# First attention of a two-attention, two-mixture-of-experts block: straight scores of two heads issued between the turned scores of two others

## The diff under test

For each unit there are now two phases on TensorE. Phase 0 makes the turned scores of heads 0 and 1 of this unit, and between them, term by term, the straight scores of heads 2 and 3 of the next unit; phase 1 the turned scores of heads 2 and 3 and the straight ones of heads 0 and 1 of the next unit. Row maxima are taken for a pair of heads at a time: four reductions a unit where two were. The wait for the copied maxima stands behind the three terms of a phase. `query2` (`second`) goes ahead of phase 0 and the projection (`project`) between the phases; steps of `close` other than `value` go ahead of the value product. The orders of ScalarE, GpSimd and VectorE are rearranged to match.

```diff
-        in_cycles = itertools.chain(*zip(self.project, self.second, self.close))
+        in_cycles = itertools.chain(*zip(self.second, self.project, self.close))
@@ GpSimd, attention_a
-                    if plan.project[unit]:
-                        start_rope(plan.project[unit])
                     mask(m, unit, 0)
                     if u % 2 == 0 and unit // 2 + 1 < NCH * G:
                         key_low(unit // 2 + 1)
+                    if plan.project[unit]:
+                        start_rope(plan.project[unit])
                     mask(m, unit, 1)
@@ VectorE
+            def pair_max(m, unit, pair):
+                dve.wait_ge(m["s_ready"], 2 * unit + pair + 1)
+                banks, cols = slice(2 - 2 * pair, 4 - 2 * pair), slice((2 - 2 * pair) * L, (4 - 2 * pair) * L, L)
+                v.tensor_reduce(M[:, 0, cols], PS[:, banks, 0:P], AX, ALU.max, negate=True)
+                ins = v.tensor_reduce(M[:, 1, cols], PS[:, banks, P:3 * P], AX, ALU.max, negate=True)
+                if pair == 1:
+                    ins.then_inc(m["max_ready"], 1)
@@ VectorE, attention_a
                     if unit + 1 < NCH * UNITS:
-                        row_max(m, unit + 1, 0)
+                        pair_max(m, unit + 1, 0)
                     if plan.second[unit]:
                         query_low(unit // 2 + 1)
+                    if unit + 1 < NCH * UNITS:
+                        pair_max(m, unit + 1, 1)
                     if plan.close[unit]:
                         closing(m, w, plan.close[unit], True)
@@ ScalarE, attention_a
                     copy_max(unit)
+                    if plan.second[unit]:
+                        step(plan.second[unit])
+                    exponent(m, unit, 0)
                     if plan.project[unit]:
                         step(plan.project[unit])
-                    if plan.second[unit]:
-                        step(plan.second[unit])
+                    if u % 2 == 0 and unit // 2 + 1 < NCH * G:
+                        key_high(unit // 2 + 1)
                     if unit % G == 1 and unit // G:
                         copy_o(m, unit // G - 1)
-                    exponent(m, unit, 0)
-                    if u % 2 == 0 and unit // 2 + 1 < NCH * G:
-                        key_high(unit // 2 + 1)
+                    exponent(m, unit, 1)
                     if normal_a(unit):
                         ...
                     if plan.close[unit]:
                         step(plan.close[unit])
-                    exponent(m, unit, 1)
@@ TensorE, attention_a: scores and turned_scores go, phase comes
+                def phase(unit, pair, next_unit):
+                    turned, straight = [(2 * pair + h, 4 + h) for h in range(2)], [(2 - 2 * pair + h, 2 - 2 * pair + h) for h in range(2)]
+                    ...
+                    if ni is not None and pair == 0:
+                        pe.wait_ge(m["queries_ready"], ni + 1)
+                        pe.wait_ge(m["keys_ready"], ni + 1)
+                    if unit >= 0 and unit + pair:
+                        pe.wait_ge(m["exp_done"], 2 * unit + pair)
+                    for term, (q, k, kt, qt) in enumerate(((q_h, k_h, k_h, q_h), (q_l, k_h, k_l, q_h), (q_h, k_l, k_h, q_l))):
+                        if ni is not None:
+                            for j, at in straight:
+                                t_.matmul(bank[at][:, P:3 * P], q[rows[j], ni % 3, nb, P:S], k[rows[j], ni % 3, nb, :], start=False, stop=False, ...)
+                        if unit >= 0:
+                            for j, at in turned:
+                                t_.matmul(bank[at][:, 0:S], kt[rows[j], i3, b_, 0:P], qt[rows[j], i3, b_, :], start=(term == 0), stop=False, ...)
+                        if ni is not None:
+                            for j, at in straight:
+                                ins = t_.matmul(bank[at][:, 0:P], q[rows[j], ni % 3, nb, 0:P], k[rows[j], ni % 3, nb, 0:P], start=False, stop=(term == 2), ...)
+                            if term == 2:
+                                ins.then_inc(m["s_ready"], 1)
+                        if unit >= 0:
+                            for j, at in turned:
+                                t_.matmul(bank[at][:, S:S + P], kt[rows[j], i3, b_, P:S], qt[rows[j], i3, b_, P:S], start=False, stop=False, ...)
+                    if unit >= 0:
+                        pe.wait_ge(m["mt_copied"], unit + 1)
+                        ...                      # the two products with sel_r for each turned head, as before
@@ TensorE, the loop over units
                     turn_max(m, unit)
                     if unit + 1 < end:
                         causal((2, 3))
-                    then, first = plan.second[unit], plan.project[unit]
-                    if first:
-                        step(first)
-                    elif then:
-                        step(then)
+                    if plan.second[unit]:
+                        step(plan.second[unit])
+                    phase(unit, 0, unit + 1)
+                    if plan.project[unit]:
+                        step(plan.project[unit])
                     if unit + 1 < end:
-                        pe.wait_ge(m["mt_copied"], unit + 1)
                         causal((0, 1))
-                        scores(unit + 1)
-                    if first and then:
-                        step(then)
-                    turned_scores(unit, 0)
+                    phase(unit, 1, unit + 1)
+                    close = plan.close[unit]
+                    if close and close.kind != "value":
+                        step(close)
                     if unit:
                         value_product(unit - 1)
-                    if plan.close[unit]:
-                        step(plan.close[unit])
-                    turned_scores(unit, 1)
+                    if close and close.kind == "value":
+                        step(close)
```

More of the change, by code:

```diff
@@ L874, in attention_a @@
                 query_low(0)
-                row_max(m, 0, 0)
+                pair_max(m, 0, 0)
+                pair_max(m, 0, 1)
                 for unit in range(NCH * UNITS):
@@ L1400, in step @@
                         common(m, w, plan, s, norm_b(s.c) if s.kind == "prep" else gate_norm_b(s.c), range(4))
-                def scores(unit):
+                def phase(unit, pair, next_unit):
+                    turned, straight = [(2 * pair + h, 4 + h) for h in range(2)], [(2 - 2 * pair + h, 2 - 2 * pair + h) for h in range(2)]
+                    rows = [slice(j * L, (j + 1) * L) for j in range(G)]
                     i, b_ = divmod(unit, 2)
                     i3 = i % 3
[L1406 to L1421, removed]
-                        pe.wait_ge(m["exp_done"], 2 * unit + pair)
[L1423 to L1429, removed]
-                    pe.wait_ge(m["mt_copied"], unit + 1)
[L1431 to L1437, removed]
@@ new lines, in phase @@
+                    ni, nb = divmod(next_unit, 2) if next_unit < NCH * UNITS else (None, None)
+                    if ni is not None and pair == 0:
+                        pe.wait_ge(m["queries_ready"], ni + 1)
+                        pe.wait_ge(m["keys_ready"], ni + 1)
+                    if unit >= 0 and unit + pair:
+                        pe.wait_ge(m["exp_done"], 2 * unit + pair)
+                    for term, (q, k, kt, qt) in enumerate(((q_h, k_h, k_h, q_h), (q_l, k_h, k_l, q_h), (q_h, k_l, k_h, q_l))):
+                        if ni is not None:
+                            for j, at in straight:
+                                t_.matmul(bank[at][:, P:3 * P], q[rows[j], ni % 3, nb, P:S], k[rows[j], ni % 3, nb, :], start=False, stop=False, skip_group_check=True)
+                        if unit >= 0:
+                            for j, at in turned:
+                                t_.matmul(bank[at][:, 0:S], kt[rows[j], i3, b_, 0:P], qt[rows[j], i3, b_, :], start=(term == 0), stop=False, skip_group_check=True)
+                        if ni is not None:
+                            for j, at in straight:
+                                ins = t_.matmul(bank[at][:, 0:P], q[rows[j], ni % 3, nb, 0:P], k[rows[j], ni % 3, nb, 0:P], start=False, stop=(term == 2), skip_group_check=True)
+                            if term == 2:
+                                ins.then_inc(m["s_ready"], 1)
+                        if unit >= 0:
+                            for j, at in turned:
+                                t_.matmul(bank[at][:, S:S + P], kt[rows[j], i3, b_, P:S], qt[rows[j], i3, b_, P:S], start=False, stop=False, skip_group_check=True)
@@ new lines, in phase @@
+                    if unit >= 0:
+                        pe.wait_ge(m["mt_copied"], unit + 1)
+                        for j, at in turned:
+                            t_.matmul(bank[at][:, 0:S], sel_r[rows[j], :], max_t[rows[j], :, :].rearrange("p b q -> p (b q)"), start=False, stop=False, skip_group_check=True)
+                        for j, at in turned:
```

(5 more changed lines are left out.)

## The computation

```python
def _L0_attn_a_ref(x, ...):                     # x: 16 x 256 x 128, 16 heads, latent width L = 32
    qkv = x @ c_attn_w.T + c_attn_b
    q, k, v = heads(...)                        # each B, H, T, 8
    q_lat = q @ q2l_w.T + q2l_b;  k_lat = k @ kv2l_w.T + kv2l_b;  v_lat = v @ kv2l_w.T + kv2l_b
    q_lat = q_lat * cos + _rotate_half(q_lat) * sin
    k_lat = k_lat * cos + _rotate_half(k_lat) * sin
    q_for_k = q_lat @ wqk_w.T + wqk_b
    att = einsum('bhql,bhkl->bhqk', q_for_k, k_lat) * L ** (-0.5)
    att = softmax(where(causal, att, -inf))
    y = (einsum('bhqk,bhkl->bhql', att, v_lat) @ l2o_w.T + l2o_b) -> B, T, C
    return y @ cproj_w.T + cproj_b

x = x + _L0_attn_a_ref(_layernorm(x), ...)
x = x + _L0_ffn_ref(_layernorm(x), ...)         # top 2 of 8 experts
x = x + _L0_attn_b_ref(_layernorm(x), ...)
x = x + _L0_ffn_ref(_layernorm(x), ...)
```

## Baseline

| | |
|---|---|
| median of three runs | 1381.22 us (1375.05 to 1394.05) |
| profiled execution | 1391.06 us, its span 1388.6 us |
| mean granted TensorE clock | 0.854 |
| busy: PE, PEld | 1096.9 us, 859.4 us |
| busy: DVE, ACT, POOL | 797.1 us, 654.8 us, 868.2 us |
| 250 to 380 us: PE, DVE, ACT, POOL | 130.00, 87.49, 80.75, 103.47 us, granted clock 0.99 |

### One profiled run, no edit

How to read it: one execution, slowest core, us unless ns; L and a number is a source line. 1 busy time by engine, 2 the same in 40 slices (tenths; PEclk the granted TensorE clock), 3 DMA queues, 4 the chain that set the end, 5 groups by cost and what they waited for, 6 DMA issues and landing times.

```text
span 1388.6 us, 31258 instructions
## 1 busy us (share of the span) xinstructions
PE 1096.9 (79%) x11163; PEld 859.4 (62%) x11164; DVE 797.1 (57%) x1878; ACT 654.8 (47%) x1214; POOL 868.2 (63%) x1173
## 2 busy tenths in 40 slices
PE   2699999999999956799935789888898647999400
PEld 1567777777777744799933456555565336999400
DVE  3556666676666538455523666666656385555322
ACT  0255656566665520455524565666666303555200
POOL 0467787788787616755326776876766347554376
PEclk9579999999999965799965887999999756999755
DMA  9000000000000010222410000000000001324122
GB/s 228 1 2 2 2 10 2 9 10 2 9 10 2 9 31 0 64 76 77 65 30 20 20 14 18 24 24 9 17 9 9 15 16 46 79 77 73 53 76 76
DMA packets 56245, 45.69 MB, mean 33 GB/s; under 512 B 13570, under 2 KB 48258, under 8 KB 56130
## 3 DMA queue, kind: packets, MB, share of 16 engines
q0 software_dynamic: 9088, 18.63, 6.5%
q1 hardware_dynamic: 39378, 22.44, 5.6%
q10 hardware_dynamic: 7664, 3.04, 1.0%
HBM read 27.57 MB, written 16.52 MB: 32 GB/s over the span
## 4 chain that ended last, share of the span: by engine, by line
PE 64%; DVE 12%; POOL 10%; ACT 5%; issue 4%; DMA 3%; ACTq 1%; DVEq 1%; POOLq 0%
PE PS L1605 10%; PE PS L1426 6%; PE PS L1385 6%; POOL got L642 5%; PE PS L1316 5%; PE PS L1318 5%; PE PS L1317 5%; PE PS L1367 4%; PE PS L1398 3%; PE PS L1414 2%; PE PS L1374 2%; PE PS L1411 2%; DMA b_cols<-in_L_ffn_b_dram 2%; DVE M L839 2%; PE PS L1429 2%
## 5 line engine op out<-in xcount | busy, mean ns | idle before, releaser
L539 POOL TENSOR_SCALAR_AFFINE_SELECT PT<-PT 128x256 f32<-128x256 f32 x512 | 207.7, 429 | 189.0 <-ACT PT L1114 187.2
L1114 ACT ACTIVATE PT<-PS 128x768 f32<-128x768 f32 x256 | 206.9, 808 | 192.4 <-PE PS L1436 105.4
L671 POOL DMA_INDIRECT xg<-normed,source x156 | 150.1, 962 | 102.6 <-PE PS L1583 70.1
L838 DVE TENSOR_REDUCE M<-PS 128x4 f32<-128x512 f32 x128 | 88.7, 693 | 197.0 <-PE PS L1414 102.0
L642 POOL DMA_INDIRECT got<-expert_rows,slot_of x128 | 122.1, 954 | 80.6 <-DMA expert_rows<-y_rows 46.3
L1242 ACT ACTIVATE hid<-PS,b_cols 128x256 f32<-128x256 f32 x312 | 122.6, 476 | 85.4 <-PE PS L1318 85.4
L839 DVE TENSOR_REDUCE M<-PS 128x4 f32<-128x1024 f32 x128 | 155.8, 1217 | 0.0
L1605 PE MATMUL PS<-W,hid 128*128 x1248 | 152.5, 275 | 1.9 <-ACT hid L1242 1.8
L1605 PEld LDWEIGHTS PS<-W,hid 128*128 128x128 f32 x1248 | 146.3, 192 | 2.7 <-issue 2.7
L1367 PE MATMUL PS<-causal_b,ident_b 128*128 128x256 bf16 x512 | 107.2, 295 | 41.9 <-DVE q_aug L899 30.1
L1385 PE MATMUL PS<-PT,v_aug 128*32 128x256 f32 (+1 forms) x2048 | 116.2, 347 | 14.7 <-POOL PT L539 14.7
(11 more groups left out here) (263 smaller groups left out, 2959.2 us busy)
## 6 DMA issues: line engine op xcount, KB each, us to landing
expert_rows<-y_rows SPq DMA_DIRECT2D x78, 128.0 KB, 1.8
normed<-xn SPq DMA_DIRECT2D x16, 256.0 KB, 2.3
xg<-normed,source POOLq DMA_INDIRECT x156, 2.8
W<-in_L_ffn_w_dram SPq DMA_DIRECT2D x1, 2048.0 KB, 15.9
got<-expert_rows,slot_of POOLq DMA_INDIRECT x128, 2.6
out_dram<-X SPq DMA_DIRECT2D x8, 256.0 KB, 2.5
b_rows<-in_L_ffn_b_dram SPq DMA_DIRECT2D x2, 512.0 KB, 3.5
X<-in_L_attn_a_x_dram ACTq DMA_DIRECT2D x2, 256.0 KB, 4.5
```

The source lines that it names most:

```text
L539: ins = nc.gpsimd.affine_select(out=diagonal, in_=diagonal, pattern=[[0, 2], [1, P]], compare_op=ALU.is_ge, fill=0.0, base=0, channel_mult ...
L671: nc.gpsimd.indirect_dma_start(out=xg[:, i % 4, b_, :], out_offset=None, in_=normed, in_offset=bass.IndirectOffsetOnAxis(ap=source[:, k:k ...
L1114: s.activation(PT[:, unit % 2, 2 * pair:2 * pair + 2, :], PS[:, 4:6, 0:3 * P], ACT.Exp).then_inc(m["exp_done"], 1)
```

## Measured

New time over old: 0.9663, so faster.

The kernel after the change takes 1339.32 us, the median of ten runs (1331.98 to 1342.86), beside 1384.58 us for the kernel before in ten runs; the ratio is 0.9663, with a 95% interval of 0.9628 to 0.9698. That is 45 us by the medians, 47 by the ratio. Beside the last experiments it was timed once more: 1337.32 us, ratio 0.9689 (0.9610 to 0.9768). All ratios go by runs in the fast state alone; of all the runs in this document one, of 1438.33 us in e5_one_block_less, was in the slow one.

The account below looks back on a forecast made before the run. TensorE was taken to bound the first attention; 1.2 us gross a unit, less 0.35 for maxima and 0.15 for pauses, gave net 0.7 us in 63 units, 44 us: 1337 us, between 1314 and 1366.

Parts of the forecast that it names:

- TensorE bounds the stage, and still will: First attention: TensorE bounds the kernel, busy for all 130 us from 250 to 380 us; the change removes work on its path.
- A term costs 0.23 us whatever number of row groups works: TensorE's scores: one row group's work sets the time, so straight heads beside turned ones cost nothing more; 0.68 us vanish.
- Gone are 0.68 us of terms, 0.22 us ahead of them and 0.31 us of waiting for the copied maxima, 1.2 us gross: TensorE, per unit: straight scores, the pause ahead of them and the wait for copied maxima go, 1.2 us gross.
- Stalls on the maxima and at the phases take 0.5 us back: TensorE, per unit: 0.35 us lost to late last pair maxima, 0.15 us to pauses at the new phases.
- The sum: First attention: net gain of 0.7 us a unit in 63 units, 44 us, giving 1337 us.
- the main term: TensorE, per unit: the 0.68 us of straight scores vanish, run beside turned scores in other row groups.
- The strongest way to the other side: Late VectorE maxima stall TensorE between units, clock falls to 1.2 GHz, 0.5 us a unit lost: 1413 us; slower's chance 0.05.

Follow-up runs that it names:

- e5_one_block_less: Kernel after the change, but four heads' straight scores by themselves, unmixed, right ahead of phase 1's turned scores; 1425.41 us, ratio 1.0264 to the kernel before.

## Looking back

### Why the prediction was right, and where not in its parts

**The main cause.** The straight scores of the next unit now run in row groups that the turned scores leave idle, and cost next to nothing. A phase with two straight and two turned heads takes 1.07 or 1.08 us from its first product to the next step (101 of 108 cases), and the turned heads alone took 1.06 or 1.07. The straight scores by themselves took 0.70 us where turned ones followed at once, and 0.89 in a block of their own. With the mixing undone and all else left in the new order, the kernel took 1396.99 us, 1.4% more than before instead of 3.4% less; a unit grew by 0.91 us. That run has such a block in every unit, the kernel before in every second one, so the 0.91 us hold the terms and the way into and out of the block. So the mixing, with the blocks that it saves, is worth the whole gain and more, and the order alone nothing.

**"TensorE bounds the stage, and still will."** Right. It is busy for 129 of 130 us after the change. With 0.41 us more work for GpSimd in each unit, whose engine was then busy for 127 of 130 us, the unit grew by only 0.09 us and the kernel took 1345.65 us (ratio to the kernel before 0.978, with an interval that overlaps that of the change itself).

**"A term costs 0.23 us whatever number of row groups works."** Right, by the starts of successive terms in the trace: 0.22 to 0.23 us with two heads, with four straight heads, and with two and two mixed. The picture of products that run strictly in turn behind it was incomplete. With all straight terms written ahead of the turned ones, the kernel took 1366.86 us in its one run and not the 1425 us that this picture gives: TensorE started products of free row groups ahead of earlier ones that still waited for theirs. Writing them in turn saves 0.24 us a phase on top of what the engine does by itself.

**"Gone are 0.68 us of terms, 0.22 us ahead of them and 0.31 us of waiting for the copied maxima, 1.2 us gross."** This is the step with wrong terms. The wait for the copied maxima was no loss to be had. From 120 to 440 us it was 14.8 us in 46 cases before, 0.32 each; after, with no wait for the maxima in that place, the same weight load has 13.9 us in 51 cases, 0.27 each, now put down to "issue". TensorE was streaming the products of the projection ahead of it all the while, so the name of the releaser said little; 0.05 us a unit was real. In its place stands what the prediction did not count. Straight scores between products of 128 rows cost 0.89 us and 0.1 ahead of them, not 0.68. In the kernel before they formed such a block of their own in every second unit, those with a `query2` step. There the gain is 1.04 us a unit, in the other units 0.43, together 0.74. (About 0.15 of the 1.04 comes from two stretches of 3.4 us at half clock in the kernel before, at 204 and 259 us, which the kernel after does not have; at the full clock the gain is 0.66 us a unit.) Nor did the 0.22 us ahead of the straight scores go as such: a phase begins behind the mask's product with the same step of 0.32 us as they did, and what went is the 0.1 us in every second unit.

**"Stalls on the maxima and at the phases take 0.5 us back."** Too much: 0.35 us were meant for the maxima and 0.15 for pauses at the new phases. The wait of the weight load for the maxima was 4.7 us in 54 units, 0.09 each. A reduction of 256 elements took 0.42 and one of 512 took 0.68 us, as forecast, and the pair's chain is 1.1 us. That the chain would be close to what covers it was right: with four heads' maxima taken at once the kernel took 1352.19 us, and TensorE waited for them in 36 of 42 units. What kept the loss small is that the first pair is done during the unit, in the shadow of phase 1. Where all straight scores came late, so that four reductions and the queries' low part stood in a row on VectorE, the kernel took 1425.41 us. Its stage was 22 us longer than with the order alone, and about 18 of these lay in units at half clock behind such a stall. The phases added no pause of their own: TensorE goes from products of 128 rows to products of 32 twice a unit after the change, and did so two or three times before.

**The sum.** 1.2 less 0.5 gave 0.7 us a unit; the middle of the stage shows 0.74, of which 0.66 at the full clock. 44 us were forecast and 45 measured. By the numbers above the gross gain was about 0.9 us (0.68, half of 0.3, and 0.05), and what went back about 0.2, an estimate: two terms were both too large by about 0.3 us and cancelled, so that the number came this close is luck, while the direction and the main term, the 0.68 us, are not. One more term was missing, the clock: in the first eight units it reaches 1.00 at about 70 us instead of 88. These units took 7.51 us each before and 5.97 after, 12.4 us together, of which 0.66 us each accounts for 5.3; the remaining 7 us go with the clock, by subtraction. So of the 51.8 us by which the profiled loop is shorter about 42 are the 0.66 us in 63 units, and about 10 the clock. The medians of the whole kernel differ by only 45. The profiled run of before lay 6 us above its median, that of after 8 us below; in which stretch the other runs differ from these two was not traced.

**"The strongest way to the other side", a stall between units and a fall of the clock to 1.2 GHz:** in the kernel after the change it did not occur. From 120 to 380 us its clock was 1.00, where before it was 0.99. Both parts exist in the form described where the straight scores come late: with all of them moved right ahead of phase 1, TensorE stood still for 1.36 us until 149.2 us for the maxima, the granted clock was 0.50 (1.2 GHz) for 34 us from 149.5 us on, and the kernel took 1425.41 us, close to the 1413 us of that way. With the maxima of four heads taken at once TensorE stalled too, for up to 0.9 us, but the clock held.

### What to carry to other kernels

Products of 32 rows leave row groups idle when fewer than four heads are at hand. Work of the next unit in the other row groups was nearly free here (0.01 us a phase), and it also saves coming in and out of a block of its own, if the consumers of that work get it in pieces, so that only the last piece is waited for. Before a wait named in a profile is counted as gain, look at whether the engine was streaming something while it "waited".

### What the runs showed of the hardware

- TensorE's products need not start in program order. With straight products ahead in the program, turned ones in other row groups started at 265.46 us, ahead of straight ones at 265.62 to 265.85. The Trainium skill, "TensorE: Matmul & The Clock Gate", section "Part 3: Packing small matmuls — row/col tiling", says that matmuls start and end in program order and only weight loads are pulled ahead; this trace shows otherwise for the starts, and the measurement decides.
- Going into and out of a block of 32-row products cost about 0.1 us ahead and 0.2 us behind (0.89 us in a block by itself, 0.70 where other 32-row products followed). The Trainium skill, "TensorEngine Tiling (Array Packing)", section "Key Properties", says that a change of the tiling mode drains the engine; the trace agrees in kind.
- The granted clock rose from 0.50 to 1.00 at about 68 to 81 us in the four traces of kernels with mixed phases, and at about 88 us in the four without (the kernel before, the order alone, terms apart, straight scores late). In the kernel before TensorE was busy for all of the 10 us from 75 to 85 us at a granted clock of 0.50, that is 1.2 GHz. Why the clock comes earlier with mixed phases was not tested.
- The granted clock fell to 0.50 behind some pauses of TensorE and not behind others. With all straight scores late it fell within 2 us behind pauses of 1.36 us (ended at 149.2 us; low for 34.1 us) and 1.35 us (at 468.7, for 10.2 us), and not behind another of 1.36 us (at 486.9) nor behind 18 of 0.76 to 0.78 us; with more work for GpSimd it fell behind one of 2.12 us (at 414.6, for 6.8 us); in the kernel after the change it did not fall behind one of 1.31 us (at 405.4). In the kernel before it fell at 204 and 259 us, for 3.4 us each, with TensorE busy for all of the time around. What brings a fall about was not tested.
